# A transformer layer with a sparse attention branch: index steps of the sparse branch split up, key rope of pair 1 moved into head 0

### What does this kernel compute?

```python
qc  = layernorm(x @ W_cq) * q_w + q_b                 # 192 wide
q   = (qc @ W_q)  -> 16 heads of 128 (nope) + 64 (rope)
kvc = (x @ W_ckv) -> 16 heads of 64 (rope) + 128 (latent)
k_nope, v = layernorm(latent) @ W_kv                  # 128 + 128
scores = ([q_nope, rope(q_pe)] . [k_nope, rope(k_pe)]) / sqrt(192), causal
attn = softmax(scores) @ v
# sparse branch: 8 index heads
top_idx = top_k(x @ W_ig, 8)                          # over the tokens, per index head
sel = (x @ W_ip)[top_idx]; sq, sk, sv = sel @ W_sq, sel @ W_sk, sel @ W_sv
io  = mean(softmax(sq sk^T / sqrt(128)) sv @ W_io)    # one vector per index head
x = layernorm(x + (attn + io) @ W_o)
x = layernorm(x + silu_gated_mlp(x, ternary(W_up), ternary(W_gate), ternary(W_down)))
```

### What was edited?

It changes the order of steps in the first pair, in the prologue and in the last pair, and the engine of two small operations; the other pairs keep their order.

- `top8` (maxima, their index, its conversion, its spread over a diagonal) becomes four steps, with steps of attention between them; `side` 2 to 4 stand later. `side` 10 to 12 stand one slot earlier in head 1.
- `ropek` of pair 1 moves from slot 0 of head 1, behind `kvn`, to head 0, right behind `kpe` 1; `qp` and `ropeq` of pair 1 move from slot 3 to slot 2; `kvn2`, `kt` and `ab` of head 2 change their slots.
- The low part of the first keys is computed once by VectorE, for rows 0 to 63, and copied to rows 64 to 127 by ScalarE (`rkl`); before, VectorE computed it twice. The scaling of `qm` 3 goes from VectorE to ScalarE.
- In the last pair the ternary steps (`tern`) and the row additions (`rowadd`) are spread over more slots, some of them ahead of the exponential.

```diff
         FIRST_HEAD = [
-            ("qk", 0, 0), ("exp", 0, 0), ("qmb", 0, 2), ("qmb", 0, 3),
-            ("qk", 0, 1), ("side", 0, 0), ...
-            ("qk", 0, 2), ("exp", 0, 2), ("qp", 0, 1), ...
+            ("qk", 0, 0), ("exp", 0, 0), ("qmb", 0, 2),
+            ("qk", 0, 1), ("qmb", 0, 3), ("side", 0, 0), ...
+            ("rk", 0, 1),
+            ("qk", 0, 2), ("rkl", 0, 1), ("exp", 0, 2), ("qp", 0, 1), ...
             ("qk", 0, 3), ("qn", 0, 1), ("rqrows", 0, 1), ("kt", 0, 1), ("exp", 0, 3), ("rkrows", 0, 0), ("rkrows", 0, 1),
-            ("ab", 1, 0), ("pv", 0, 0), *t(0, 2), ("top8", 0, 0), ("kvn2", 0, 2), ("vsh", 0, 1), ("wkv", 1, 0),
-            ("qk", 0, 4), ("exp", 0, 4), ("side", 0, 2), *t(0, 3), ("stk", 1, 0), ("stq", 1, 0), ("kvn2", 0, 3), ("vs", 1, 0),
-            ("kt", 1, 0), ("side", 0, 3),
-            ("qk", 0, 5), ("pv", 0, 1), ("exp", 0, 5), ("kt", 1, 1), ("side", 0, 4), ("wosp", 2, 0), ("wqn", 2, 0), ("wqp", 1, 0),
-            *t(0, 4), ("qn", 1, 0), ("wo", 0, 0),
-            ("qk", 0, 6), ("side", 0, 5), ("exp", 0, 6), ("qn", 1, 1), *t(0, 5), ("wo", 0, 1), ("side", 0, 6), ("kv", 1, 0),
-            ("qk", 0, 7), ("kpe", 1, 0), ("side", 0, 7), ("exp", 0, 7), ("kv", 1, 1), ("pv", 0, 2), *t(0, 6),
-            ("side", 0, 8), ("kpe", 1, 1), ("kv", 1, 2), ("kv", 1, 3), ("side", 0, 9)]
+            ("ab", 1, 0), ("pv", 0, 0), *t(0, 2), ("kvn2", 0, 2), ("vsh", 0, 1), ("wkv", 1, 0),
+            ("qk", 0, 4), ("exp", 0, 4), ("top8", 0, 0), *t(0, 3), ("stk", 1, 0), ("stq", 1, 0), ("kvn2", 0, 3), ("vs", 1, 0),
+            ("qn", 1, 0), ("top8", 0, 1), ("kt", 1, 0), ("top8", 0, 2), ("qn", 1, 1),
+            ("qk", 0, 5), ("pv", 0, 1), ("exp", 0, 5), ("top8", 0, 3), ("kt", 1, 1), ("side", 0, 2), *t(0, 4), ("side", 0, 3),
+            ("wosp", 2, 0), ("wqn", 2, 0), ("wqp", 1, 0), ("side", 0, 4), ("wo", 0, 0),
+            ("qk", 0, 6), ("side", 0, 5), ("exp", 0, 6), *t(0, 5), ("side", 0, 6), ("wo", 0, 1), ("kv", 1, 0), ("kpe", 1, 0),
+            ("qk", 0, 7), ("kpe", 1, 1), ("ropek", 1, 0), ("side", 0, 7), ("exp", 0, 7), ("kv", 1, 1), ("side", 0, 8), ("pv", 0, 2),
+            *t(0, 6), ("kv", 1, 2), ("side", 0, 9), ("kv", 1, 3)]
...
-                    add(4, True, ("wabs", 0, 3), ("tern", 0, 0), ("tern", 0, 1), ("wosp", 2, 0))
-                    add(5, True, ("wtot", 0, 1), ("tern", 0, 2), ("tern", 0, 3))
-                    add(6, True, ("tern", 0, 4), ("tern", 0, 5), ("wabs", 0, 4), ("wosp", 3, 0))
-                    add(7, True, ("tern", 0, 6), ("tern", 0, 7), ("wabs", 0, 5))
+                    add(4, True, ("wabs", 0, 3), ("tern", 0, 0), ("wosp", 2, 0))
+                    slots[5].insert(0, ("tern", 0, 1))
+                    add(5, True, ("wtot", 0, 1), ("tern", 0, 2))
+                    slots[6].insert(0, ("tern", 0, 3))
+                    add(6, True, ("tern", 0, 4), ("wabs", 0, 4), ("wosp", 3, 0))
+                    slots[7].insert(0, ("tern", 0, 5))
+                    add(7, True, ("tern", 0, 6), ("wabs", 0, 5))
                 else:
+                    slots[0].insert(0, ("tern", 0, 7))
                     add(0, True, ("wtot", 0, 2))
-                    add(1, True, ("rowadd", 0, 0), ("rowadd", 0, 1), ("rowadd", 0, 2), ("rowadd", 0, 3), ("tern", 0, 8))
+                    add(1, True, ("rowadd", 0, 0), ("rowadd", 0, 1), ("tern", 0, 8))
+                    add(2, True, ("rowadd", 0, 2), ("rowadd", 0, 3))
...
-                add(1, first, ("side", 0, 10))
-                add(2, first, ("side", 0, 11))
-                add(3, first, ("side", 0, 12))
+                add(0, first, ("side", 0, 10))
+                add(1, first, ("side", 0, 11))
+                add(2, first, ("side", 0, 12))
                 add(0, more and not first, ("qp", 1, 0))
                 add(0, more, ("kvn", 1, 0))
-                add(0, first, ("ropek", 1, 0))
                 add(1, more and not first, ("qp", 1, 1), ("ropeq", 1, 0))
-                add(1, more, ("kvn2", 1, 0), ("stk", n, 0))
+                add(1, more and not first, ("kvn2", 1, 0))
+                add(1, more, ("stk", n, 0))
                 add(2, True, *t(h, 1), ("wo", m, 3))
-                add(3, first, ("qp", 1, 0), ("qp", 1, 1), ("ropeq", 1, 0))
-                add(2, more, ("kvn2", 1, 1))
+                add(2, first, ("qp", 1, 0), ("qp", 1, 1), ("ropeq", 1, 0))
+                add(2, more and not first, ("kvn2", 1, 1))
...
+                add(3, first, ("ab", n, 0), ("kvn2", 1, 0))
...
+                add(4, first, ("kvn2", 1, 1), ("kt", n, 0))
...
+                add(5, first, ("kt", n, 1))
...
+                    if kind == "rkl":
+                        act.wait_ge(rk0_ready[c], 1)
+                        copy(KL[0][64:128, half(c)], KL[0][0:64, half(c)].bitcast(F32)).then_inc(rk0_ready[c], 1)
...
                     if kind == "rk":
-                        dve.wait_ge(rk0_mul[c], 5)
-                        for rows in (slice(0, 64), slice(64, 128)):
-                            dve.tensor_tensor(KL[0][rows, half(c)], KX[0:64, 0, half(c)], KD[0][0:64, half(c)].bitcast(F32),
-                                              ALU.subtract).then_inc(rk0_ready[c], 1)
+                        dve.wait_ge(rk0_mul[c], 4)
+                        dve.tensor_tensor(KL[0][0:64, half(c)], KX[0:64, 0, half(c)], KD[0][0:64, half(c)].bitcast(F32),
+                                          ALU.subtract).then_inc(rk0_ready[c], 1)
```

More of the change, by code:

```diff
@@ L312, in attention_and_mlp @@
         FIRST_HEAD = [
-            ("qk", 0, 0), ("exp", 0, 0), ("qmb", 0, 2), ("qmb", 0, 3),
-            ("qk", 0, 1), ("side", 0, 0), ("side", 0, 1), ("exp", 0, 1), ("kvs", 0, 3), ("kvag", 0, 1), *t(0, 0), ("rk", 0, 1),
-            ("qk", 0, 2), ("exp", 0, 2), ("qp", 0, 1), ("qps", 0, 1), ("ropeq", 0, 1), ("kvn2", 0, 1), *t(0, 1),
+            ("qk", 0, 0), ("exp", 0, 0), ("qmb", 0, 2),
+            ("qk", 0, 1), ("qmb", 0, 3), ("side", 0, 0), ("side", 0, 1), ("exp", 0, 1), ("kvs", 0, 3), ("kvag", 0, 1), *t(0, 0),
@@ L316, in attention_and_mlp @@
+            ("rk", 0, 1),
+            ("qk", 0, 2), ("rkl", 0, 1), ("exp", 0, 2), ("qp", 0, 1), ("qps", 0, 1), ("ropeq", 0, 1), ("kvn2", 0, 1), *t(0, 1),
             ("qk", 0, 3), ("qn", 0, 1), ("rqrows", 0, 1), ("kt", 0, 1), ("exp", 0, 3), ("rkrows", 0, 0), ("rkrows", 0, 1),
-            ("ab", 1, 0), ("pv", 0, 0), *t(0, 2), ("top8", 0, 0), ("kvn2", 0, 2), ("vsh", 0, 1), ("wkv", 1, 0),
-            ("qk", 0, 4), ("exp", 0, 4), ("side", 0, 2), *t(0, 3), ("stk", 1, 0), ("stq", 1, 0), ("kvn2", 0, 3), ("vs", 1, 0),
@@ L392, in head_steps @@
                 add(0, last, ("rw", 3, 0))
-                add(1, first, ("side", 0, 10))
-                add(2, first, ("side", 0, 11))
-                add(3, first, ("side", 0, 12))
+                add(0, first, ("side", 0, 10))
+                add(1, first, ("side", 0, 11))
+                add(2, first, ("side", 0, 12))
                 add(0, more and not first, ("qp", 1, 0))
                 add(0, more, ("kvn", 1, 0))
-                add(0, first, ("ropek", 1, 0))
                 add(1, more and not first, ("qp", 1, 1), ("ropeq", 1, 0))
-                add(1, more, ("kvn2", 1, 0), ("stk", n, 0))
+                add(1, more and not first, ("kvn2", 1, 0))
+                add(1, more, ("stk", n, 0))
                 add(2, True, *t(h, 1), ("wo", m, 3))
-                add(3, first, ("qp", 1, 0), ("qp", 1, 1), ("ropeq", 1, 0))
-                add(2, more, ("kvn2", 1, 1))
-                add(3, more, ("kt", n, 0))
+                add(2, first, ("qp", 1, 0), ("qp", 1, 1), ("ropeq", 1, 0))
+                add(2, more and not first, ("kvn2", 1, 1))
+                add(3, more and not first, ("kt", n, 0))
                 add(3, True, ("pv", h, 0), *t(h, 2))
-                add(3, more, ("kt", n, 1))
+                add(3, more and not first, ("kt", n, 1))
+                add(3, first, ("ab", n, 0), ("kvn2", 1, 0))
                 add(4, True, *t(h, 3), ("wo", h, 0))
-                add(4, more, ("ab", n, 0))
+                add(4, more and not first, ("ab", n, 0))
+                add(4, first, ("kvn2", 1, 1), ("kt", n, 0))
                 add(5, True, ("pv", h, 1), *t(h, 4))
+                add(5, first, ("kt", n, 1))
                 add(5, more, ("qn", n, 0), ("vs", n, 0), ("stq", n, 0))
@@ L436, in attention_and_mlp @@
         PRO_PE = (each("qc", 0, 1, 2, 3) + each("kpe", 0) + each("qc", 4, 5, 6, 7) + each("kv", 0, 1) + each("qm", 0, 1) +
-                  each("ab", 0) + each("kpe", 1) + each("qp", 0) + each("qps", 0) + each("qn", 0) + each("kv", 2, 3) +
-                  each("kt", 0) + each("qm", 2, 3) + each("wb", 0))
+                  each("ab", 0) + each("kpe", 1) + each("qp", 0) + each("qps", 0) + each("qn", 0) + each("kv", 2) +
+                  each("kt", 0) + each("kv", 3) + each("qm", 2, 3) + each("wb", 0))
```

(19 more changed lines are left out.)

### What does the profiler show before the change?

How to read it: one execution, slowest core, us unless ns; L and a number is a source line. 1 busy time by engine, 2 the same in 40 slices (tenths; PEclk the granted TensorE clock), 3 DMA queues, 4 the chain that set the end, 5 groups by cost and what they waited for, 6 DMA issues and landing times.

```text
span 705.6 us, 14178 instructions
## 1 busy us (share of the span) xinstructions
PE 656.5 (93%) x4502; PEld 594.8 (84%) x4502; DVE 469.6 (67%) x1295; ACT 398.6 (56%) x931; POOL 375.0 (53%) x335
## 2 busy tenths in 40 slices
PE   8879999499999999999999999999999999889895
PEld 6658988499888988899889988998889888779795
DVE  5884456257576657666666666676666676987986
ACT  4764347164657456654765476647565657545552
POOL 7874034837283638454735483547435644640564
PEclk9887999799999999999999999999999999999999
DMA  7207003331234115410551046103710373000001
GB/s 245 93 9 172 1 30 90 85 74 54 66 94 88 52 37 117 92 52 0 125 120 52 0 99 146 52 0 89 156 52 0 89 212 109 9 1 1 1 16 46
DMA packets 23551, 49.85 MB, mean 71 GB/s; under 512 B 3168, under 2 KB 16352, under 8 KB 21600
## 3 DMA queue, kind: packets, MB, share of 16 engines
q1 hardware_dynamic: 22144, 47.82, 27.0%
q10 hardware_dynamic: 1376, 1.64, 0.7%
HBM read 16.94 MB, written 1.05 MB: 26 GB/s over the span
## 4 chain that ended last, share of the span: by engine, by line
PE 55%; DVE 13%; ACT 9%; issue 9%; POOL 7%; DMA 1%; SPq 1%; ACTq 0%; DVEq 0%; POOLq 0%
PE J L831 9%; PE J L833 9%; PE J L832 9%; PE J L864 4%; DVE PTl L1288 3%; PE SC L851 3%; PE SC L852 3%; PE SC L853 3%; PE SC L854 3%; PE SC L855 3%; POOL rstd L701 3%; ACT kvraw L1242 3%; ACT Pb L1149 3%; PE SC L1045 2%; PE SC L1046 2%
## 5 line engine op out<-in xcount | busy, mean ns | idle before, releaser
L1288 DVE TENSOR_TENSOR PTl<-J,PTh 128x512 fp32r<-128x512 f32 (+1 forms) x192 | 102.4, 553 | 67.5 <-ACT PTh L1132 66.8
L1149 ACT ACTIVATE Pb<-SC,nm 128x128 f32<-128x128 f32 (+7 forms) x128 | 94.8, 740 | 57.9 <-DVE nm L1354 57.2
L1354 DVE CUSTOM_DVE_ANT_0 SC<-SC,mask 128x128 f32<-128x128 f32 (+7 forms) x128 | 97.4, 761 | 38.1 <-PE SC L855 34.5
L1132 ACT ACTIVATE PTh<-J 128x512 fp32r<-128x512 f32 (+1 forms) x192 | 88.3, 491 | 17.2 <-PE J L864 16.2
L864 PE MATMUL J<-ident,Pb 128*128 128x128 f32 x576 | 88.3, 281 | 5.6 <-ACT Pb L1149 5.1
L831 PE MATMUL J<-PTh,Vh 128*128 128x256 f32 x320 | 88.1, 275 | 5.3 <-DVE PTl L1288 5.2
L832 PE MATMUL J<-PTl,Vh 128*128 128x256 f32 x320 | 89.6, 280 | 0.0
L833 PE MATMUL J<-PTh,Vl 128*128 128x256 f32 x320 | 89.5, 280 | 0.0
L851 PE MATMUL SC<-KNh,QNh 128*128 128x128 f32 (+2 forms) x192 | 70.0, 365 | 11.5 <-DMA QS<-RQl 9.5
L864 PEld LDWEIGHTS J<-ident,Pb 128*128 128x128 f32 x576 | 64.9, 143 | 13.4 <-ACT Pb L1149 6.7
L1132 ACT ACTIVATE ATh<-J 128x256 fp32r<-128x256 f32 x64 | 24.5, 382 | 78.6 <-PE J L833 77.9
(11 more groups left out here) (309 smaller groups left out, 1912.5 us busy)
## 6 DMA issues: line engine op xcount, KB each, us to landing
KK<-RK SPq DMA_DIRECT2D x30, 512.0 KB, 6.3
QS<-RQh SPq DMA_DIRECT2D x15, 256.0 KB, 7.1
QS<-RQl SPq DMA_DIRECT2D x15, 256.0 KB, 6.2
KX<-KX SPq DMA_DIRECT2D x14, 256.0 KB, 2.3
QX<-QX SPq DMA_DIRECT2D x14, 256.0 KB, 2.4
r_kv<-in_W_ckv SPq DMA_DIRECT2D x7, 384.0 KB, 3.4
r_o<-in_W_o SPq DMA_DIRECT2D x18, 128.0 KB, 3.3
r_qn<-in_W_qT SPq DMA_DIRECT2D x16, 128.0 KB, 3.1
```

Of the source, the lines that this page charges most:

```text
L1132: return act.activation(o, i, ACT.Copy)
L1149: act.activation(Pb[i % 2][:, w], SC[i % 2][:, s], ACT.Exp, bias=nm[:, i % 2:i % 2 + 1], scale=-1.0, accum_out=sm[:, b, i:i + 1]).then_inc ...
L1288: dve.tensor_tensor(o, i, h.bitcast(F32), ALU.subtract).then_inc(done[kind], 1)
L1354: dve.tensor_tensor_reduce(out=SC[i % 2][:, s], in0=SC[i % 2][:, s], in1=mask[:, 128 * (7 - i):S], scale=-SCALE, scalar=HIGH, op0=ALU.add, ...
```

### How fast was the old version?

| what | value |
|---|---|
| median of 3 runs | 707.88 us (707.68 to 710.36) |
| the profiled execution, its time | 707.47 us |
| its span | 705.6 us |
| mean granted TensorE clock | 0.979 |
| PE busy | 656.5 us, 93% |
| DVE busy | 469.6 us, 67% |
| ACT busy | 398.6 us, 56% |
| POOL busy | 375.0 us, 53% |

### What happened to the run time?

Run time went down by 1.5%.

| what | before | changed |
|---|---|---|
| median | 709.12 us (4 runs, 707.68 to 710.57: the three of the section before and a fourth) | 698.01 us (4 runs, 696.18 to 700.67) |
| ratio, 95% interval | | 0.985 (0.981 to 0.989) |
| profiled execution, its span | 705.6 us | 695.6 us |
| both again, beside experiment 5 | 707.69 us (11 runs) | 697.03 us (5 runs, 695.84 to 697.27), ratio 0.9845 (0.9832 to 0.9857) |

A forecast was written before the change was run, and what follows sets the result against it. The prediction took TensorE to bound the kernel, with the change acting where it starves. Its terms, 9.5 + 3 + 5 + 1.5 = 19 us, gave 689 us, range 682 to 698.

The forecast's parts named there:

- the step on the index chain: Head 0, sparse branch: spreading index steps and moving their product behind tile 5 nearly ends the 4.3 us stall; 5 us.
- Rope and wait: Start of head 2: key rope in head 0 and earlier query projection let query rope start near 108 us, ending the wait.
- 9.5 and 3 us: Head 2: 9.5 us from the ended wait for stacked query rows, some 3 us from TensorE's half clock after it.
- Statistics late by up to 3 us, hidden: GpSimd, pair 1: key rope ahead of the latent's statistics can delay them 3 us; later normalisation steps should hide it.
- Last pair: Last pair: 2.8 us of ten are idle around the ternary steps; spreading these may return 1.5 us.

The follow-up runs named there:

- experiment 5: Kernel before with only pair 1's key rope in head 0 and head 1's new order: 703.19 us, ratio 0.994; changed kernel rerun beside it: 697.03 us.

### Why was the prediction right in its main cause and wrong in its size?

The main cause of the gain is as forecast: the key rope of pair 1, started in head 0 while GpSimd was idle, ends TensorE's 9.5 us wait at the start of head 2 and the half clock behind it. With the key rope put back and all else changed the wait was 9.3 us and the kernel took 704.85 us, 7.8 us more than the changed kernel's 697.03 us, and 2.9 us less than the 707.7 us of the kernel before. Five of its ten runs took about 703 us and five about 707, so the rope's move is worth 6 us by the first and 10 by the second. The gain was little more than half of what was forecast because the step on the index chain failed, and because a stall that the moved rope makes in head 1 was not in the sum.

- **Rope and wait: right, with one condition unsaid.** Forecast was a query rope at 108 us, stacked before TensorE needs it; it started at 107.27 us, the last store of its rows was issued at 118.69 us, and TensorE got to head 2 at 130.1 us. The key rope could begin at 85.80 us because the change also projects the raw keys one score tile earlier, which the forecast did not name: in the two kernels that moved the rope without this it began at 93.18 and 93.75 us. The terms were 9.5 and 3 us; the profile shows 9.3 us at head 2's first score tile and 2.4 us more two tiles on, where the clock had been 0.50 and is 1.00. The Trainium skill, "TensorE: Matmul & The Clock Gate", section "What's actually happening", says that the clock gate lets through half or all of the pulses, 1.2 or 2.4 GHz; the trace agrees, with whole stretches at 0.50 and 1.00.
- **The index chain: wrong, the largest miss.** The step said that the stall behind the sparse branch's index "goes almost wholly", 5 us with the prologue in it, capped by the load of the sparse weights. TensorE never waited for the weights. The stall moved from score tile 4 to tile 5 and shrank from 4.3 to 3.6 us, and the half clock behind it lasted until after 68 us instead of 62. At the point that the step named, the product with the sparse weights, 0.4 us was gained (70.68 for 71.10), though the prologue alone had brought 2.1. With the old order of these steps put back into the changed kernel it took 694.32 us and was not slower, and from score tile 0 to tile 6 it took 36.5 us where kernels with the split took 39.2 to 39.6: the split earned nothing. Part of the index's lateness is VectorE held by GpSimd, below: the index's last two steps, a cast of 8x8 elements and a product of 8x64, took 0.85 and 0.75 us, the latter ending at 56.17, GpSimd's instruction at 56.09 us. That was no better before (0.99 and 0.78 us); in the kernel with the old order put back they took 0.35 and 0.21 us.
- **What was not in the sum at all: a new stall in head 1.** TensorE waits 2.6 us behind the reduction of score tile 5, and the gain falls there by 3.2 us. The moved rope caused it. The GpSimd instructions of the query rope, 15 us earlier with it, now run where VectorE casts the sparse branch's vector (8 and 2 elements in each of 128 partitions), and VectorE waits for them: 0.89 and 0.98 us for casts that took 0.16 and 0.17 us before. With the key rope put back they took 0.17 us each, and head 1 took 25.2 us from its first score tile to its seventh, as before the change (25.0), where the changed kernel takes 28.2. With these casts moved into GpSimd's gap at 102 us they took 0.16 and 0.17 us again, the stall fell to 0.6 us, and head 2 was reached 3.6 us earlier from the same point of head 1. The kernel took 694.31 us against 697.03, though the intervals of the two just overlap. Moved to a later slot instead, beside another GpSimd instruction, the first cast took 2.03 us and the stall only moved (695.80 us).
- **Statistics late by up to 3 us, hidden: the delay did not come.** The forecast said that the key rope can delay the latent's statistics. In the changed kernel GpSimd had ended the key rope at 96.7 us, before the statistics could start, at 97.76 us. The delay comes where the keys' projection stays late: with the rope's move alone the statistics started at 104.0 us, ScalarE waited 6.2 us for them, and the kernel took 704.03 us, only 3.7 us less than before.
- **Last pair: mis-sized.** 1.5 us forecast, 0.3 measured from head 2 to the end: the gain is 9.65 us at the start of the last pair, 10.9 at that of the last head, and 10.0 at the end. In a second profile of the changed kernel it falls from 10.8 to 10.4 us over the last pair, so this term isn't known to better than a microsecond; ten microseconds around the ternary steps hold 7.86 us of TensorE work for 7.21.

The measured terms add up: in the profiles 9.3 + 2.4 + 0.4 + 0.3 = 12.4, less 3.2 in head 1, plus 0.9 ahead of head 1, come to 10.1 by rounded numbers, for 10.0 us of the spans.

The parts do not add. The rope's move alone gave 3.7 us, all the rest without it 2.9, together 10.7. Without the move head 2 waits 9.3 us for GpSimd's chain; without the rest the move meets late statistics. That the wait also hides gains made ahead of it isn't shown: the profile with the rope put back had gained nothing by head 1 (95.48 us for 95.27). The move with head 1's new order gave 4.5 us, and there the same two casts took 1.22 and 2.19 us: a shift of 2 to 3 us changes which GpSimd instruction VectorE runs into. How the last 6.2 us divide among the prologue, the earlier key projection and the last pair wasn't tried; the index steps earned none of them.

### What carries over to other kernels?

Before work is moved onto an idle engine, list what the other engines do in the stretch it will fill, small instructions too: here a rope moved to fill GpSimd's idle time made casts of 8 elements per partition take 0.9 us on VectorE's path, and the stage around them lost 3.2 us, where the whole change gained 10. A chain that is split to hide its stall has to be followed to its consumer: here the last link of the index chain and the product that waits for it moved one score tile on together, and the stall moved with them. And parts of a change need not add: 3.7 us for one part alone and 2.9 for all the others were 10.7 together, so a part has to be priced both by adding it to the old kernel and by taking it out of the new one.

### What did the runs show of the hardware?

**Some of VectorE's instructions from SBUF to SBUF, however small, end only with GpSimd's.** In the changed kernel, DVE and POOL between 112 and 116 us (timelines):

```profile
113.01 0.69 DVE L1299 TENSOR_TENSOR KNl<-J,KNh 128x512 fp32r<-128x512 f32 x1 [1.91 <-ACT KNh L1141]
113.61 0.89 DVE L1533 CAST ioThl<-ioT 128x8 fp32r<-128x8 f32 x1
114.54 0.17 DVE L1535 TENSOR_TENSOR ioThl<-ioT,ioThl 128x8 fp32r<-128x8 f32 x1
114.74 0.98 DVE L1538 CAST iocol<-ioThl 128x2 fp32r<-128x2 f32 x1
```

```profile
112.11 2.37 POOL L648 TENSOR_TENSOR QX<-QX 128x1024 f32<-128x1024 f32 x1
114.67 1.04 POOL L653 CAST RQh<-QX 128x1024 fp32r<-128x1024 f32 x1 [0.19 <-POOL QX L648]
```

The casts end at 114.50 and 115.72 us, GpSimd's instructions at 114.48 and 115.71. The instruction between them fell into GpSimd's pause and took 0.17 us. The first row reads one operand from PSUM (`J`), ran beside the same GpSimd instruction, and took 0.69 us as elsewhere. The same cast of 8 elements per partition took 0.16 or 0.17 us with GpSimd idle, in three kernels, and 0.89 to 2.03 us beside it in six profiles, each time ending within 0.1 us of a GpSimd instruction. The Trainium skill, "SBUF — State Buffer", section "Who interferes with whom", says the same: VectorE's casts can take a second port pair that it shares with GpSimd, and "whoever issues first gets the shared pair for the whole instruction". The trace agrees with the order of issue as well, as in each of these casts GpSimd had begun first.

Not every instruction from SBUF to SBUF is held. The search for the index reads 1024 elements of an SBUF tile, lay wholly within a GpSimd instruction in the changed kernel, and ended 0.4 us before it (timelines of DVE and POOL); it took 1.21 us in all nine profiles, whatever GpSimd did.

```profile
51.12 1.21 DVE L1314 FIND_INDEX8 i<-m,QX 8x8 uint32<-8x1024 f32 x1
```

```profile
50.86 1.84 POOL L704 TENSOR_TENSOR Wckl<-r_kv,Wckh 128x768 fp32r<-128x768 f32 x1
```

**The same stall is not always followed by half clock.** Behind the 2.6 us stall in head 1 the changed kernel's profile has this stretch, and that of the kernel with the old index order, with the same 2.6 us stall, the second:

```profile
116.00:120.00 4.00, 3.01 (x8) 0.69 0.20 42
```

```profile
116.00:120.00 4.00, 4.00 (x24) 1.00 0.70 146
```

Executions of one kernel differ too. The ten of the changed kernel without the rope's move lie at 702.9 to 703.3 us with a mean granted clock of 0.979, and at 706.4 to 708.0 us with 0.973 to 0.976, and none between. The one profiled, at 707.8 us, lost at least 3.1 us before its first score tile: TensorE was busy for 1.92 us from 4 to 8 us and had a clock of 0.50 from 8 to 12, and the tile was at 34.40 us. The five other profiles with this prologue have the tile at 30.8 to 31.3 us. None of the group near 703 us was profiled, so it is likely, and not shown, that this parts the two. A difference of 2 to 3 us in such a kernel needs the trace beside the times.
